# Reordering the stretch between two attentions of a two-layer kernel: x transposed ahead of the first key unit, constants made in waits, the kept part of x summed beforehand, and two operand splits moved into the loop

## The diff under test

It changes the order of work on every engine between the attentions.

- On TensorE the small products of the constants and the transposes of x stand ahead of the first key unit; the warm-up products are 6 instead of 10, and the 14 ahead of the third key transpose are gone; the transposes of the selected mix stand behind the third unit and its product behind the fourth; the transposes of the second norm and the first query unit move ahead by one step; the transpose of the first query unit goes to another PSUM bank.
- On GpSimd the memsets of constants come ahead of the root of the norm; the split of the context's second entry goes to VectorE; the split of the context tokens (`tokens_lo`) goes into the loop, at n = 1 and 3.
- On VectorE the update is split: `keep_rest` adds xs * rest to x beforehand, and `update` adds the product once it is there. The choice stands ahead of the first scaling.
- On ScalarE the squares of xs come ahead of the first unit's, the sigmoid and the table load of the exponential stand earlier, and the copies of the context tokens go into the loop, at n = 0 and 2.

```diff
@@ -794,8 +794,8 @@
     FIRST_Q = B * KT
-    TOKENS_AT = 3
-    WARM = 10
+    TOKENS_AT = 2
+    WARM = 6
     STEPS = range(-1, HEADS + G)
@@ -870,7 +870,7 @@
 def unit_tbank(m):
-    return ptbank if m < FIRST_Q and m % 2 else tbank
+    return sbank[1] if m == FIRST_Q else ptbank if m < FIRST_Q and m % 2 else tbank
@@ -918,8 +918,6 @@
     pool.memset(eps[:, :], RMS_EPS).then_inc(setup_p, 1)
-    snorm.root_of(pool)
-
     pool.memset(own[:, :], 1.0).then_inc(setup_p, 1)
@@ -930,9 +928,7 @@
     pool.memset(ones[:, :], 1.0).then_inc(setup_p, 1)
-    for b in range(1, B):
-        pool.wait_ge(ctxT_hi, b + 1)
-        pool.tensor_tensor(ctxT[1][:, :, b, :].bitcast(FP32R), ctxT_rows[:, :, b, :], ctxT[0][:, :, b, :], ALU.subtract).then_inc(ctxT_split[b], 1)
+    snorm.root_of(pool)
     pool.wait_ge(setup_p, 1)
@@ -943,14 +939,15 @@
-    for m in range(FIRST_Q - 1):
+    def tokens_lo(b):
+
+        pool.wait_ge(tok_hi, b + 1)
+        pool.tensor_tensor(ctx_tok[1][:, b, :, :].bitcast(FP32R), tok_rows[:, b, :, :], ctx_tok[0][:, b, :, :], ALU.subtract).then_inc(tok_split, 1)
+
+    for m in range(3):
         root_of(m)
     tnorm.root_of(pool)
-    root_of(FIRST_Q - 1)
-    for b in range(B):
-        pool.wait_ge(tok_hi, b + 1)
-        pool.tensor_tensor(ctx_tok[1][:, b, :, :].bitcast(FP32R), tok_rows[:, b, :, :], ctx_tok[0][:, b, :, :], ALU.subtract).then_inc(tok_split, 1)
-    for m in range(FIRST_Q, LEAD):
+    for m in range(3, LEAD):
         root_of(m)
@@ -967,6 +964,8 @@
             root_of(n + LEAD)
+        if n in (1, 3):
+            tokens_lo(n // 2)
         if 8 <= n < 16:
@@ -1031,6 +1030,11 @@
+    def tokens_hi(b):
+
+        act.wait_ge(pre.tok_in, 32 * B)
+        act.activation(ctx_tok[0][:, b, :, :].bitcast(FP32R), tok_rows[:, b, :, :], ACT.Copy).then_inc(tok_hi, 1)
+
     def select_tokens(b):
@@ -1048,36 +1052,34 @@
         act.activation(ctxT[0][:, :, b, :].bitcast(FP32R), ctxT_rows[:, :, b, :], ACT.Copy).then_inc(ctxT_hi, 1)
-    act.wait_ge(pre.sel_in, pre.SEL_LOADS)
-    act.activation(mdsq[:, :], pre.md[:, :], ACT.Square, accum_out=md2[:, :]).then_inc(sq_done, 1)
+        if b == 0:
+            act.wait_ge(pre.sel_in, pre.SEL_LOADS)
+            act.activation(mdsq[:, :], pre.md[:, :], ACT.Square, accum_out=md2[:, :]).then_inc(sq_done, 1)
...
         select_tokens(b)
+    for b in range(B):
+        select_squares(b)
     square(0)
-    for b in range(B):
-        select_squares(b)
-    square(1)
     act.wait_ge(arg_ready, 1)
     act.activation(gate[:, :, :], gate[:, :, :], ACT.Sigmoid).then_inc(gate_ready, 1)
+    square(1)
+    for b in range(B):
+        select_mix(b)
     square(2)
+    act.activation(tables[:, 1:2], ident[0:N, 0:1], ACT.Exp, scale=0.0)
     unit_hi(0)
-    for b in range(B):
-        select_mix(b)
     square(3)
+    unit_hi(1)
     square(4)
-    unit_hi(1)
-    square(5)
-    act.activation(tables[:, 1:2], ident[0:N, 0:1], ACT.Exp, scale=0.0)
-    act.wait_ge(pre.tok_in, 32 * B)
-    for b in range(B):
-        act.activation(ctx_tok[0][:, b, :, :].bitcast(FP32R), tok_rows[:, b, :, :], ACT.Copy).then_inc(tok_hi, 1)
-    unit_hi(2)
     for b in range(B):
...
         act.activation(xnT[0][:, b, :, :].bitcast(FP32R), sbank[b][:, 0:DT * S].rearrange("p (t s) -> p t s", t=DT), ACT.Copy).then_inc(t_hi, 1)
+    square(5)
+    unit_hi(2)
+    square(FIRST_Q)
     unit_hi(3)
-    square(FIRST_Q)
     unit_hi(4)
@@ -1099,6 +1101,8 @@
             square(n + LEAD)
+        if n in (0, 2):
+            tokens_hi(n // 2)
         for g in range(NG):
@@ -1223,45 +1227,53 @@
+    def keep_rest(b):
+
+        dve.scalar_tensor_tensor(out=upd[:, b, :], in0=xs[:, b, :], scalar=rest[:, b:b + 1], in1=x_all[:, b, :],
+                                 op0=ALU.mult, op1=ALU.add).then_inc(upd_out, 1)
+
     def update(b):
+        dve.wait_ge(upd_out, b + 1)
         dve.wait_ge(upds, b + 1)
-        dve.scalar_tensor_tensor(out=upd[:, b, :], in0=xs[:, b, :], scalar=rest[:, b:b + 1], in1=sbank[b][0:S, :],
-                                 op0=ALU.mult, op1=ALU.add).then_inc(upd_out, 1)
-        dve.wait_ge(upd_out, b + 1)
-        dve.tensor_tensor(x_all[:, b, :], x_all[:, b, :], upd[:, b, :], ALU.add).then_inc(x_updated, 1)
+        dve.tensor_tensor(x_all[:, b, :], sbank[b][0:S, :], upd[:, b, :], ALU.add).then_inc(x_updated, 1)
...
     dve.tensor_tensor(ctxT[1][:, :, 0, :].bitcast(FP32R), ctxT_rows[:, :, 0, :], ctxT[0][:, :, 0, :], ALU.subtract).then_inc(ctxT_split[0], 1)
+    setup_products()
     dve.wait_ge(snorm.roots, 1)
...
         snorm.apply(dve, b, x_all[:, b, :], xs[:, b, :]).then_inc(xs_ready, 1)
-    setup_products()
     setup_rows()
+    for b in range(1, B):
+        dve.wait_ge(ctxT_hi, b + 1)
+        dve.tensor_tensor(ctxT[1][:, :, b, :].bitcast(FP32R), ctxT_rows[:, :, b, :], ctxT[0][:, :, b, :], ALU.subtract).then_inc(ctxT_split[b], 1)
     for b in range(B):
...
     gate_arguments()
+    choose()
+    for b in range(B):
+        keep_rest(b)
     scale(0)
-    choose()
     scale(1)
-    unit_lo(0)
     for b in range(B):
...
     tnorm.statistics(dve, x_all)
+    unit_lo(0)
     scale(2)
+    dve.wait_ge(tnorm.roots, 1)
+    for b in range(B):
+        tnorm.apply(dve, b, x_all[:, b, :], xn[:, b, :]).then_inc(xn_ready, 1)
     unit_lo(1)
-    dve.wait_ge(tnorm.roots, 1)
-    for b in range(B):
-        tnorm.apply(dve, b, x_all[:, b, :], xn[:, b, :]).then_inc(xn_ready, 1)
     scale(3)
-    unit_lo(2)
     for b in range(B):
...
                           ALU.subtract).then_inc(t_out, 1)
+    unit_lo(2)
     scale(4)
@@ -1272,9 +1284,9 @@
     dve.tensor_scalar(g_col[:, :], g_col[:, :], SCALE, None, ALU.mult).then_inc(gcol_ready, 1)
+    scale(FIRST_Q)
     unit_lo(4)
     unit_lo(5)
-    scale(FIRST_Q)
     dve.wait_ge(gcol_ready, 1)
@@ -1344,7 +1356,7 @@
         if m >= 2:
-            pe.wait_ge(t_out, bank_use(m - 2 if m <= FIRST_Q else m - 1) + 1)
+            pe.wait_ge(t_out, bank_use(m - 2 if m < FIRST_Q else m - 3 if m == FIRST_Q else m - 1) + 1)
         for j in range(G):
@@ -1433,41 +1445,39 @@
     keep_warm(pe, mbank[0], ident, WARM)
-    unit(0)
+    setup_rows()
     for b in range(B):
...
         ins.then_inc(xsT_done, 1)
-    setup_rows()
     for b in range(B):
         select_products(b)
+    unit(0)
     unit(1)
     unit(2)
+    pe.wait_ge(mix_at, 1)
+    for b in range(B):
+        pe.transpose(sbank[b][0:W2, 0:S], mix_s[:, b, :], ident[0:S, 0:S]).then_inc(mixT_done, 1)
     unit(3)
+    for b in range(B):
+        pe.wait_ge(mixT_out, b + 1)
+        pe.matmul(sbank[b][0:S, :], mixT_s[:, b, :], pre.w2[:, :], start=True, stop=True).then_inc(upds, 1)
     unit_T(0)
     unit(4)
-    pe.wait_ge(mix_at, 1)
-    for b in range(B):
-        pe.transpose(sbank[b][0:W2, 0:S], mix_s[:, b, :], ident[0:S, 0:S]).then_inc(mixT_done, 1)
     unit_T(1)
-    for b in range(B):
-        pe.wait_ge(mixT_out, b + 1)
-        pe.matmul(sbank[b][0:S, :], mixT_s[:, b, :], pre.w2[:, :], start=True, stop=True).then_inc(upds, 1)
     unit(5)
-    pe.wait_ge(t_out, 1)
-    keep_warm(pe, tbank, ident, 14)
-    unit_T(2)
     for b in range(B):
...
         ins.then_inc(trs, 1)
+    unit_T(2)
+    unit(FIRST_Q)
     unit_T(3)
-    unit(FIRST_Q)
+    unit(FIRST_Q + 1)
     unit_T(4)
     unit_T(5)
-    unit(FIRST_Q + 1)
     unit_T(FIRST_Q)
```

More of the change, by code:

```diff
@@ L1056, in _ @@
                 select_tokens(b)
-            square(0)
             for b in range(B):
                 select_squares(b)
-            square(1)
+            square(0)
             act.wait_ge(arg_ready, 1)
             act.activation(gate[:, :, :], gate[:, :, :], ACT.Sigmoid).then_inc(gate_ready, 1)
-            square(2)
-            unit_hi(0)
+            square(1)
             for b in range(B):
                 select_mix(b)
+            square(2)
+            act.activation(tables[:, 1:2], ident[0:N, 0:1], ACT.Exp, scale=0.0)
+            unit_hi(0)
             square(3)
+            unit_hi(1)
             square(4)
-            unit_hi(1)
-            square(5)
-            act.activation(tables[:, 1:2], ident[0:N, 0:1], ACT.Exp, scale=0.0)
-            act.wait_ge(pre.tok_in, 32 * B)
-            for b in range(B):
-                act.activation(ctx_tok[0][:, b, :, :].bitcast(FP32R), tok_rows[:, b, :, :], ACT.Copy).then_inc(tok_hi, 1)
-            unit_hi(2)
             for b in range(B):
@@ L1253, in _ @@
             tnorm.statistics(dve, x_all)
+            unit_lo(0)
             scale(2)
-            unit_lo(1)
             dve.wait_ge(tnorm.roots, 1)
@@ L1258, in _ @@
                 tnorm.apply(dve, b, x_all[:, b, :], xn[:, b, :]).then_inc(xn_ready, 1)
+            unit_lo(1)
             scale(3)
-            unit_lo(2)
             for b in range(B):
@@ L1441, in _ @@
                 ins.then_inc(xsT_done, 1)
-            setup_rows()
             for b in range(B):
                 select_products(b)
+            unit(0)
             unit(1)
             unit(2)
-            unit(3)
```

(10 more changed lines are left out.)

## The computation

```python
x = x + L0_xattn(layernorm(x), ctx_1024)     # first cross-attention, 16 heads of 32
x = x + L0_ffn(layernorm(x))                 # selection of one of 8 experts per token
x = x + L1_xattn(layernorm(x), ctx_1024)     # second cross-attention, 16 heads of 128
x = x + L1_ffn(layernorm(x))                 # routed experts

def L0_ffn(x):                               # x is (tokens, 512), already normalised
    x_diff = x[:, None] - select_mean_diff[None, :, None]
    x_diff = x_diff / norm(x_diff, axis=3)
    score = (einsum('nds,bntd->bnts', select_weight, x_diff) ** 2).sum(-1)
    gate = sigmoid(imp_slope * (score - imp_center))
    sel_scale, sel_idx = gate.max(axis=1), gate.argmax(axis=1)
    mod_x = einsum('btdh,btd->bth', lora_update[sel_idx], x - debias_w[sel_idx])
    degen_up = einsum('btdh,bth->btd', lora_degen[sel_idx], mod_x)
    return (1 - sel_scale) * x + sel_scale * (bias_w[sel_idx] + degen_up)

def L1_xattn(x, ctx):                        # ctx has 375 tokens of 256 values
    q, k, v = rmsnorm(x @ Wq, gq), rmsnorm(ctx @ Wk, gk), ctx @ Wv
    return (softmax(q k^T / sqrt(128)) v) @ Wo
```

## The kernel as it stood

| | before |
|---|---|
| time, median of 3 runs | 381.16 us (381.02 to 381.33) |
| profiled execution: its time | 381.88 us |
| profiled execution: span of the slowest core | 380.0 us |
| busy share of the span, that core | PE 92%, PEld 72%, DVE 67%, ACT 53%, POOL 36% |
| granted TensorE clock, 108.7 to 114.0 us | 0.68 of full speed |
| granted TensorE clock, 114 to 152 us | 1.00 |
| PE busy, 114 to 124, 124 to 134, 134 to 145 us | 10.00, 9.87, 10.18 us |
| PE busy, 145 to 152 us | 5.84 us |

### Profiler output for the unedited kernel

The page is one execution under the profiler, slowest core; times in us unless marked ns, Lnnn a source line. Parts: engine busy times, 40 slices in busy tenths (PEclk is TensorE's granted clock), DMA queues, the critical chain, the costliest instruction groups (busy, mean ns, idle before and its releaser), DMA issues. The chain is left out here.

```text
span 380.0 us, 6180 instructions; the slowest of 8 cores (375.9 to 380.0 us)
## 1 busy us (share of the span) xinstructions
PE 348.4 (92%) x2095; PEld 271.9 (72%) x2095; DVE 254.6 (67%) x621; ACT 203.0 (53%) x703; POOL 138.1 (36%) x165
## 2 busy tenths in 40 slices
PE   7698898899979988989999999999997779999996
PEld 6234454555658766878888878888876669999974
DVE  0576899747946876659776686658576267898600
ACT  1024776956855756658566774656343133575300
POOL 1034168599314563314555382223022041600000
PEclk9699999999989999999999999999998999999999
DMA  4982994000000007300810030103089244000000
GB/s 99 318 247 51 271 237 89 0 3 1 2 1 2 1 2 216 116 2 3 272 59 2 0 113 0 55 2 111 3 230 336 85 119 180 1 2 3 0 24 26
DMA packets 17171, 31.16 MB, mean 82 GB/s; under 512 B 4722, under 2 KB 5234, under 8 KB 17140
## 3 DMA queue, kind: packets, MB, share of 16 engines
q1 hardware_dynamic: 16372, 30.13, 27.1%
q10 hardware_dynamic: 768, 0.63, 0.9%
HBM read 30.24 MB, written 0.46 MB: 81 GB/s over the span
## 5 line engine op out<-in xcount | busy, mean ns | idle before, releaser
L942 POOL TENSOR_TENSOR a_msq<-a_msq,a_eps 125x4 f32<-125x4 f32 (+1 forms) x32 | 11.2, 352 | 78.5 <-ACT a_squares L984 78.5
L944 POOL TENSOR_TENSOR a_root<-a_msq,neg_half 125x4 f32<-125x4 f32 (+1 forms) x32 | 38.5, 1202 | 2.5
L984 ACT ACTIVATE a_squares<-a_proj 125x128 bf16<-125x128 f32 (+1 forms) x112 | 29.5, 288 | 8.2 <-PE a_proj L1319 8.2
L1015 ACT ACTIVATE a_probsT_hi<-a_pt 125x336 fp32r<-125x336 f32 x31 | 14.5, 468 | 28.4 <-PE a_m L1319 24.5
L1160 DVE TENSOR_TENSOR a_probsT_lo<-a_pt,a_probsT_hi 125x336 fp32r<-125x336 f32 x31 | 15.5, 500 | 21.2 <-ACT a_probsT_hi L1015 21.2
L984 ACT ACTIVATION_READ_ACCUMULATOR a_squares<-a_proj 125x1 f32 (+1 forms) x112 | 24.4, 220 | 0.0
L1129 DVE TENSOR_TENSOR a_kn<-a_proj,a_root 125x512 f32<-125x512 f32 (+1 forms) x28 | 19.2, 687 | 7.0 <-POOL a_root L944 6.5
L1006 ACT ACTIVATE a_probs<-a_s,a_nmax 112x375 f32<-112x375 f32 x32 | 18.7, 584 | 7.7 <-DVE a_nmax L1148 7.6
L1148 DVE TENSOR_REDUCE a_nmax<-a_s 112x1 f32<-112x375 f32 x32 | 17.3, 541 | 6.2 <-PE a_s L1319 6.1
L660 PEld LDWEIGHTS a_pt<-ident,a_probs 112*125 112x125 f32 x84 | 12.6, 187 | 12.3 <-issue 4.6
L1367 PE MATMUL a_pt<-ident,a_probs 112*125 112x112 f32 x93 | 15.8, 279 | 4.3 <-DVE a_probsT_lo L1160 4.3
(11 more groups left out here) (413 smaller groups left out, 1142.0 us busy)
## 6 DMA issues: line engine op xcount, KB each, us to landing
pre_wq_loaded<-in_L_xattn_Wq SPq DMA_DIRECT2D x4, 1024.0 KB, 9.1
a_wo_loaded<-in_L_xattn_Wo SPq DMA_DIRECT2D x4, 1024.0 KB, 8.9
pre_late_w_gate_loaded<-in_L_ffn_W_gate SPq DMA_DIRECT2D x1, 2752.0 KB, 14.9
pre_late_w_up_loaded<-in_L_ffn_W_up SPq DMA_DIRECT2D x1, 2752.0 KB, 22.0
f_w_down_loaded<-in_L_ffn_W_down SPq DMA_DIRECT2D x1, 2560.0 KB, 11.2
pre_wk_loaded<-in_L_xattn_Wk SPq DMA_DIRECT2D x4, 512.0 KB, 5.9
a_wv<-in_L_xattn_Wv SPq DMA_DIRECT2D x4, 512.0 KB, 4.6
a_wq<-in_L_xattn_Wq SPq DMA_DIRECT2D x1, 1024.0 KB, 13.8
```

The source lines that it names most:

```text
L944: pool.tensor_tensor(root[0:rows, m % 4, :], msq[0:rows, m % 4, :], neg_half[0:rows, :].broadcast_to([rows, G]), ALU.pow).then_inc(roots, 1)
L984: ins = act.activation(squares[0:rows, m % 4, cols], unit_bank(m)[0:rows, cols], ACT.Square, scale=SCALE, accum_out=msq[0:rows, m % 4, j:j ...
L1015: act.activation(probsT[0][:, :, n % G, :].bitcast(FP32R), pt_bank(n)[0:KR, 0:KT * S].rearrange("p (t s) -> p t s", t=KT), ACT.Copy).then_ ...
```

## A guess before measuring

TensorE's own order, full only in part through filler, was taken to hold the chain of x between the attentions. 381.16 us less 2.4 at the first score plus 0.6 in the loop gave 379.4 us, range 378.0 to 380.8.

## On the chip

Run time went down by 0.78%.

The changed kernel takes 378.39 us (median, 377.51 to 379.47) beside 381.39 us for the kernel before in the same comparison; the ratio is 0.9922, with a 95% interval of 0.9903 to 0.994, so 3.0 us less (2.3 to 3.7). The profiled execution took 379.31 us, the span of its slowest core is 377.4 us. Medians are over all executions, while ratios leave out a few that took much longer, such as one of 389.17 us of the kernel before, so the two differ a little.

The account below looks back on a forecast made before the run.

Parts of the forecast that it names:

- the transposes of x 2.0 us sooner: Between the attentions, TensorE's transposes of x were to start near 114.6 instead of 116.58 us, a gain of 2.0 us.
- choosing first 0.7 us: Between the attentions, making the choice ahead of the first scaling was to gain 0.7 us.
- one pass for the update 1.5 us: Update of x: one pass instead of two after the product, with the sum made beforehand, was to gain 1.5 us.
- less 0.5 us for new neighbours in the order: Between the attentions: query split behind one more scaling, update product behind a key unit, together a loss of 0.5 us.
- 3.7 us was forecast for the start of the first query unit: Query projection ahead of the second attention: to start about 3.7 us sooner, gains of 4.2 less 0.5 us.
- 1.3 us given back at a scaling: Sixth key unit's scaling was to wait for a transpose behind the second query unit, giving back about 1.3 us.
- 0.6 us lost in the loop to the two splits: In the loop, GpSimd's context split (3.62 us) and ScalarE's copies make first iterations wait for latencies: 0.6 us charged.
- forecast of 2.4 us at the first score: First score of the second attention: to come 2.4 us sooner, after about 1.3 us was given back.
- The rival, a lower clock: Between the attentions, fewer fillers and new gaps put TensorE at 1.2 GHz longer: 385.6 us with loop stalls; slower, chance 0.08.

## Afterwards

### Why the prediction was right, and which of its terms were off

The forecast was 379.4 us with a range of 378.0 to 380.8; 378.39 us was measured, 3.0 us below the kernel before (ratio 0.9922, 0.9903 to 0.994).

**The cause of the gain: the steps of x no longer stand behind key units in TensorE's order.** The prediction read this from the kernel before: x normalised and waiting while TensorE did warm-up products and a key unit, and 14 products of the identity later, in a wait. That was right. With the first key unit alone put back ahead of the transposes of x, the kernel took 380.11 us, 1.5 us more by the ratios, and the first row maximum (VectorE's first reduction of scores) came later by the unit's 1.4 us on all but one of the cores that begin at full clock. Both halves of the chain must be moved: with only the selection's half moved ahead, the mix that follows from the choice was ready 2.66 us sooner on the cores at full clock, yet its transposes stood behind five key units as before, and the kernel gained only 0.8 us (380.53 us). In the full change the key units fill the wait for the second norm, where the identity products had been: 4.05 us of filler went out of TensorE's order between the first selection product and the first score, 1.85 us of idle time came in, and the first score came 2.20 us sooner on the slowest core of each profiled execution, the first row maximum 2.35 us in the mean over all cores. Two parts of the change were never run alone: the warm-up cut from ten products to six, and the later transposes (of the mix and of the second norm) moved ahead.

**Step: the transposes of x 2.0 us sooner.** Mis-sized: 1.42 us on the profiled cores, which began at a low clock, and 0.90 us on those that began at full clock. The forecast let them start when x was normalised; warm-up and the constants' products ahead of them still lasted until 114.77 us. At the selection's results the gain was 1.81 us on the profiled cores, as the transposes were no longer followed by other products.

**Step: choosing first 0.7 us, one pass for the update 1.5 us, less 0.5 us for new neighbours in the order.** 1.7 us was forecast in all and 1.68 us came (3.10 at the query units less 1.42 at the transposes), but by other parts. 0.39 us came between the transposes and the selection's results; 0.41 us by the choice (2.22 us at the mix, 1.81 at the selection's results), where VectorE had first to wait 0.16 us for the sigmoid; 0.88 us net by the update and the second norm. The one-pass update is worth 1.25 us by itself up to the first row maximum, as the trace shows with the two passes put back and TensorE kept busy in the wait; that kernel took 379.83 us, by the ratios 0.5 us more than the changed one, which is within the noise. Together with the transposes, 3.7 us was forecast for the start of the first query unit and 3.10 us came; on the cores at full clock it was 3.53 us.

**Step: 1.3 us given back at a scaling.** Something was given back, 0.90 us (3.10 to 2.20), but not as forecast. The forecast named the scaling of the sixth key unit and its wait for a transpose behind the second query unit. The scaling that meets such a transpose is that of the first query unit, and VectorE stood idle for it for only 0.23 us, up to 139.78 us. The root it needs was there at 138.60 us; most of the time between, VectorE was busy with the sixth key unit's scaling and small constants, which stand ahead of it in its order and came late, as the instruction before them had waited 2.51 us for ScalarE's copy. With the splits put back ahead of the loop the root was made 1.1 us later, and the scaling still waited 0.22 us for the transpose.

**Step: 0.6 us lost in the loop to the two splits.** Failed. From the first row maximum to the sixth output both kernels need about 133.9 us, and with the splits put back ahead of the loop the kernel took 378.52 us, the same within the interval. In neither place do the splits hold back anything that the time shows. That the forecast of 2.4 us at the first score came so near 2.20 us is in part luck: the start of the query unit gained 0.6 us less than forecast, and 0.4 us less was given back.

**What the sum left out.** 3.0 us were measured where the first row maximum gives 2.35. The rest would agree with a dip of the clock near 290 us that costs 1.55 us on a core and was seen on five cores of the execution before and two of the one after. It wasn't shown that the change causes this: such a dip was on all eight cores where the update in two passes left TensorE waiting, and on none with that wait filled, but also on none with the splits put back, at the time of the changed kernel (378.52 us). What decides it from core to core stays open.

**The rival, a lower clock.** It did not come true, and the runs show how near it was. With the update in two passes TensorE waited 1.89 us instead of 0.66 us for the second norm; the granted clock fell to 0.66 and 0.50 in the query unit after it, its products took 0.63 instead of 0.39 us, and the kernel took 382.97 us, slower than the one before. Eight identity products in that wait brought it to 379.83 us, 3.6 us less by the ratios. In the same way the kernel before, with its 14 identity products taken away and nothing else changed, became slower by 0.9 us (382.45 us beside 381.65 us in the same comparison; 0.4 to 1.4 us by the interval). The two levels are 1.2 and 2.4 GHz. The Trainium skill, "TensorE: Matmul & The Clock Gate", Part 1, says that "the default state is throttled, and activity releases the throttle", and the traces of these two runs agree: on the slowest core of each, the fall followed a stretch in which TensorE was busy for 0.28 to 0.61 of 2 to 2.5 us. But little activity wasn't always followed by a fall: with the first key unit put back, TensorE waited 2.06 to 2.09 us for the mix on all eight cores, and the clock fell behind that wait, to 0.52, on one of them only. So the identity products in the old kernel were no waste that could simply be dropped. The change could drop them because it put key units into the wait and shortened it, to 0.66 us on the profiled core.

### What to carry to other kernels

Where an engine looks full, look for the rows that do nothing: the gain of a reordering is the filler that real work replaces, less the new gaps. In an engine that works in order, move every step of the chain ahead of the independent work, the last as well as the first; with only the first half moved, 0.8 of the 3.0 us came here. Filler in a wait is to be replaced by work, not removed, and after a reordering the stretches of granted clock behind each remaining gap are to be read, on every core, as the same gap can be followed by a fall on one and by none on the next.

### What the runs showed of the hardware that was not expected

With the update in two passes, a wait of 1.89 us on TensorE (0.61 us busy of 2.5 us) was followed, 1.5 us of work later, by two stretches of 2 us at 0.66 and 0.50 of the clock, at a cost of 1.5 us up to the first row maximum; the clock fell so on all eight cores. In the changed kernel no fall followed gaps of 0.66 to 0.78 us. Yet with the first key unit put back a wait of 2.06 to 2.09 us was followed by a fall on one core of eight. In the wait of 1.89 us, 8 products of the identity, 1.95 us of work, gave back 3.6 us by the ratios.

The clock at the start of the stretch differs from core to core in one execution: 0.74 to 0.80 of full speed between 108.5 and 115 us on some, 1.00 on others. In the kernel before, the slower start costs 0.6 us up to the first row maximum (37.4 beside 36.8 us), in the changed one 1.0 us (35.1 beside 34.14 us), as the chain of x now follows the warm-up directly: six warm-up products took 2.24 to 2.79 us on the cores of the first kind and 1.60 us on those of the second.
